# Decoder layer on eight cores: the first value tile of each pair goes to bank T0, ahead of the output's turn, and one output projection goes into the last pair

## The diff under test

Three things change, on TensorE, ScalarE and VectorE alike. The two value tiles of a pair go to T0 and PJ0, before to PJ0 and PJ1. The first of them is projected, and read by ScalarE, ahead of the turn of the output. The output projection of group 2 (pairs 4 and 5) is taken out of pair 6; one half of it is done in pair 7 ahead of the contributions, the other behind them, and VectorE adds the halves ahead of the state sums and behind them.

```diff
+        VALUES_BANKS = (T0, PJ0)
+        PROJECT_LATE = 2
...
 # TensorE
+            def project_late(u):
+                if u == 0:
+                    evacuated_last(T1)
+                    pe.wait_ge(w_lo_done, OUT1 + 1)
+                pairs = slice(2 * PROJECT_LATE, 2 * PROJECT_LATE + 2)
+                token_major(PJ[u], tb, (wout_hi[:, pairs], wout_lo[:, pairs]), u)
...
                     project_qk(p + 1, 0)
+                else:
+                    project_late(0)
                 contributions(p)
                 if not last_pair:
                     project_qk(p + 1, 1)
+                else:
+                    project_late(1)
+                for g, t in values_in(p)[:1]:
+                    pe.wait_ge(w_lo_done, (VG01, VG1, VG2, VG3)[g] + 1)
+                    values_gate(g, t, VALUES_BANKS)
                 if p >= 1:
                     turn_og(p - 1)
-                for g, t in values_in(p)[:1]:
-                    pe.wait_ge(w_lo_done, (VG01, VG1, VG2, VG3)[g] + 1)
-                    values_gate(g, t, PJ)
                 claim(OA)
...
                 for g, t in values_in(p)[1:]:
-                    values_gate(g, t, PJ)
+                    values_gate(g, t, VALUES_BANKS)
...
-                if p >= 2 and p % 2 == 0:
+                if p >= 2 and p % 2 == 0 and p // 2 - 1 != PROJECT_LATE:
                     evacuated_last(T1)
                     out_project(p // 2 - 1, PJ)
...
 # ScalarE
+                for g, t in values_in(p)[:1]:
+                    values_gate(g, t, VALUES_BANKS)
                 if p >= 1:
                     high(T1, tb_hi[:, (p - 1) % 2, :])
-                for g, t in values_in(p):
-                    values_gate(g, t, PJ)
+                for g, t in values_in(p)[1:]:
+                    values_gate(g, t, VALUES_BANKS)
...
 # VectorE
                 mask()
+                if p == PAIRS - 1:
+                    add_projected(0, PJ0, xw).then_inc(evacuated[PJ0], 1)
                 sum_states()
+                if p == PAIRS - 1:
+                    add_projected(1, PJ1, xw).then_inc(evacuated[PJ1], 1)
...
-                if p >= 2 and p % 2 == 0:
+                if p >= 2 and p % 2 == 0 and p // 2 - 1 != PROJECT_LATE:
```

## The program it belongs to

```python
def _L0_attn_ref(x, w_qkv, w_gate, w_out):          # T=512, DIM=256, H=16, D=64
    qkv = (x @ w_qkv).reshape(b, t, 3, H, D)
    q, k, v = (qkv[:, :, 0], qkv[:, :, 1], qkv[:, :, 2])
    gate = jax.nn.sigmoid((x @ w_gate).reshape(b, t, H, D))
    q = jax.nn.elu(q) + 1.0
    k = jax.nn.elu(k) + 1.0
    k_cum = jnp.cumsum(k, axis=1)
    kv = jnp.cumsum(k[..., None, :] * v[..., :, None], axis=1)
    numerator = jnp.einsum('bthj,bthij->bthi', q, kv)
    denominator = jnp.einsum('bthj,bthj->bth', q, k_cum)
    out = numerator / (denominator[..., None] + 1e-06)
    out = out * gate
    return out.reshape(b, t, H * D) @ w_out
...
x = _layernorm(x + _L0_attn_ref(x, ...), axis=-1)
x = _layernorm(x + _L0_xattn_ref(x, ctx, ctx, ...), axis=-1)   # softmax attention, 16 heads of 16
x = _layernorm(x + _L0_ffn_ref(x, ...), axis=-1)               # a linear map through an FFT
```

## Baseline

| what | before |
|---|---|
| median of 3 runs | 218.33 us (217.31 to 218.56) |
| the profiled execution: span of its slowest core | 216.2 us |
| spans of its 8 cores | 211.5 to 216.2 us |
| granted TensorE clock, mean of each core | 0.992 to 1.000 |
| TensorE busy | 191.0 us (88%) |
| VectorE busy | 146.2 us (68%) |
| ScalarE busy | 109.7 us (51%) |
| shares of the chain that ended last | TensorE 61%, VectorE 26%, DMA 5%, ScalarE 3% |

### Its profile

One profiled execution on the slowest core, in us unless ns is written; L12 is line 12 of the kernel. 1 busy time (PEld: TensorE's weight loads), 2 busy tenths in 40 slices (PEclk: granted clock), 3 DMA queues, 4 the chain that ended last, 5 costly groups with the idle time before them and its releaser, 6 DMA issues.

```text
span 216.2 us, 3792 instructions; the slowest of 8 cores (211.5 to 216.2 us)
## 1 busy us (share of the span) xinstructions
PE 191.0 (88%) x1436; PEld 142.7 (66%) x1436; DVE 146.2 (68%) x355; ACT 109.7 (51%) x223; POOL 29.1 (13%) x31
## 2 busy tenths in 40 slices
PE   0298999999999999999988997989999999999960
PEld 0276888787796979878977985744544444755740
DVE  0505756887866677686778575899787897462373
ACT  2409956456425452352401534657768676585432
POOL 8100292000000660000000030570000000000000
PEclk9999999999999999999999999999999999999997
DMA  2992089200020399106000015022100000000002
GB/s 53 314 250 112 0 216 309 87 3 2 9 91 0 70 122 127 73 3 235 8 5 0 0 46 103 0 63 58 30 1 5 2 2 4 1 0 3 0 0 97
DMA packets 9057, 13.51 MB, mean 62 GB/s; under 512 B 1232, under 2 KB 6032, under 8 KB 9040
## 3 DMA queue, kind: packets, MB, share of 16 engines
q1 hardware_dynamic: 8480, 12.88, 24.0%
q0 software_dynamic: 128, 0.26, 0.4%
q10 hardware_dynamic: 432, 0.13, 0.3%
HBM read 9.57 MB, written 0.52 MB: 47 GB/s over the span
## 4 chain that ended last, share of the span: by engine, by line
PE 61%; DVE 26%; DMA 5%; ACT 3%; issue 3%; DVEq 0%; SPq 0%; ACTq 0%
PE ps_PJ L329 20%; DVE rowmax L1059 13%; PE ps_OA L615 5%; PE ps_S L329 4%; PE ps_S L408 4%; PE ps_T L329 4%; DMA arena<-in_w_vg 3%; PE ps_OA L442 3%; PE ps_OB L442 3%; DVE state L931 3%; PE ps_OB L421 2%; DMA arena<-arena 2%; PE ps_T L414 2%; PE ps_OB L439 2%; DVE arena L920 2%
## 5 line engine op out<-in xcount | busy, mean ns | idle before, releaser
L1059 DVE TENSOR_REDUCE rowmax<-ps_S 128x1 f32<-128x512 f32 x43 | 28.1, 682 | 5.1 <-PE ps_S L581 3.9
L865 ACT ACTIVATE arena<-ps_T 128x512 f32<-128x512 f32 x33 | 18.7, 604 | 3.6 <-PE ps_T L604 3.5
L581 PE MATMUL ps_S<-keys_area,arena 96*128 96x512 bf16 x43 | 16.1, 382 | 0.9 <-DMA arena<-arena 0.4
L736 ACT ACTIVATE arena<-ps_PJ 128x512 f32<-128x512 f32 x16 | 9.7, 606 | 13.2 <-PE ps_PJ L329 13.2
L604 PE MATMUL ps_T<-arena,keys_area 98*128 98x256 bf16 x86 | 15.8, 273 | 0.3 <-ACT arena L865 0.3
L1059 DVE TENSOR_REDUCE rowmax<-ps_PJ 128x1 f32<-128x512 f32 x21 | 14.3, 682 | 2.1 <-PE ps_PJ L581 1.6
L329 PE MATMUL ps_PJ<-ta_hi,wqk_hi 128*128 128x512 f32 x32 | 14.1, 439 | 0.9 <-DVE wqk_lo L915 0.9
L920 DVE SCALAR_TENSOR_TENSOR arena<-arena 128x512 f32<-128x512 f32 x16 | 11.1, 692 | 4.3 <-ACT arena L737 4.1
L615 PE MATMUL ps_OA<-arena,v 128*32 128x256 f32 x176 | 12.9, 386 | 0.0
L329 PE MATMUL ps_PJ<-ta_hi,wqk_lo 128*128 128x512 f32 x32 | 12.6, 394 | 0.0
L329 PE MATMUL ps_PJ<-ta_lo,wqk_hi 128*128 128x512 f32 x32 | 12.6, 392 | 0.0
(11 more groups left out here) (252 smaller groups left out, 518.4 us busy)
## 6 DMA issues: line engine op xcount, KB each, us to landing
keys_area<-arena SPq DMA_DIRECT2D x12, 128.0 KB, 5.7
arena<-arena SPq DMA_DIRECT2D x22, 64.0 KB, 2.7
keys_area<-in_w_vg SPq DMA_DIRECT2D x2, 512.0 KB, 8.4
keys_area<-in_w_qk SPq DMA_DIRECT2D x2, 512.0 KB, 10.0
arena<-in_w_out SPq DMA_DIRECT2D x2, 512.0 KB, 5.8
arena<-in_dft SPq DMA_DIRECT2D x1, 768.0 KB, 5.6
arena<-in_x_turned SPq DMA_DIRECT2D x2, 256.0 KB, 6.4
arena<-in_w_vg SPq DMA_DIRECT2D x2, 256.0 KB, 7.1
```

Source lines behind the costliest of these rows:

```text
L581: pe.matmul(ps[bank][:], qs[0:STACK, h, t * P:(t + 1) * P], ks[0:STACK, h, :], start=True, stop=True).then_inc(full_dve[bank], 1)
L736: act.activation(e_part[:, side, :], ps[PJ[side]][:], ACT.Exp)
L865: act.activation(probs[n % 3][:, 2 * jj:2 * jj + 2, :], ps[bank][:].rearrange("p (h t) -> p h t", h=2), ACT.Exp).then_inc(evacuated[bank], 1)
L1059: dve.tensor_reduce(dst, ps[bank][:], X, ALU.max).then_inc(evacuated[bank], 1)
```

## On the chip

The edit saved 1.4% of the run time.

| what | before | after |
|---|---|---|
| median, same comparison | 217.82 us (217.1 to 218.56, 4 runs) | 214.13 us (213.06 to 214.35, 4 runs) |
| ratio | | 0.9862 (95% interval 0.9824 to 0.99) |
| profiled execution: time, span of the slowest core | span 216.2 us | 214.35 us, span 212.6 us |
| spans of the 8 cores | 211.5 to 216.2 us | 208.9 to 212.6 us |
| first pair's scores to the end of the span, median of 8 cores | 185.7 us | 182.0 us |

The kernel is faster by 1.4% by the ratio. The two medians lie 3.7 us or 1.7% apart, a quotient of 0.983, which is inside the interval. The spans of the cores differ by several microseconds, but nearly all of that lies ahead of the first pair's scores, which start anywhere between 26.0 and 30.4 us before and between 26.8 and 30.6 us after. Measured from those scores to the end, the eight cores of either kernel agree within 0.5 us.

What follows compares the result with a forecast made beforehand. TensorE was taken to set the pace through the eight pairs. Gains of 1.7 us (waits in pairs 1 to 5) and 1.1 us (moved projection) summed to 2.8 us, or 215.5 us, range 214.3 to 217.0.

Steps and rivals of the forecast that it cites:

- The five waits of 0.33 us: Pairs 1 to 5: TensorE waits 0.33 us for PJ0 before the first value tile; all 1.7 us counted as gained.
- T0 is free long before that: Pairs 1 to 5: only the keys' copy held T0, so the first value tile can start straight behind the key projection.
- VectorE's idle stretches should take up the later low part: Pairs 1 to 5: turn, low part and VectorE's work behind it come over a microsecond later; VectorE's idle time absorbs that.
- The projection, 2.8 us out of pair 6: Pair 6 loses the 2.80 us output projection; its 1.40 us halves go where TensorE waits in pair 7.
- The last pair lengthened by 1.7 us: Pair 7: gating starts near 117.6, not 115.89, 1.7 us later, leaving 1.1 of the projection's 2.80 us.
- the additions end before the low part: Pair 7: VectorE's two additions, 0.64 us each, were said to end before the gating's start near 117.6.
- The way to the other side: VectorE's order delays five pairs by 0.6 us, last pair gains nothing: 219.6 us; chance of slower by over 0.5%: 0.05.

## Review

### Why the prediction was right in direction and near in size, and where its terms missed

**What made the kernel faster.** TensorE sets the pace in this stage, and it waits less, in two places that were measured apart. From the first pair's scores to the end, the kernel before took 185.7 us. With the value tiles' new banks and order alone it took 183.4, since TensorE no longer waited in pairs 1 to 4 for the bank of the first tile; with the output projection moved alone it took 184.2, since half of those 2.8 us fell into waits of the last pair. Together that is 3.7 us, and the whole change measured 3.7 (ratio 0.9862, interval 0.9824 to 0.99; medians 217.82 and 214.13 us).

**The total.** The forecast was a gain of 2.8 us, to 215.5 us from 218.33, or a ratio of 0.987. The measured ratio of 0.9862 would make it 215.3. The medians of the comparison show a larger gain, 3.7 us, as the marks in the traces do; the 0.9 us over the forecast are 0.6 in the waits and 0.3 in the last pair, both below. The median of 214.13 us lies 0.2 us under the range's lower end of 214.3, and the kernel before came out 0.5 us under the 218.33 that the forecast started from.

**The five waits of 0.33 us, counted as 1.7 us: mis-sized, and counted once too often.** Pairs 1 to 4 gained 0.58 us each, 2.3 in all, and pair 5 nothing. The idle column runs from the recorded end of one operation to the start of the next. Where nothing holds the value tile behind the output's turn, it starts 0.25 us before the turn's recorded end, and a wait takes that overlap away too: 0.33 + 0.25 = 0.58. The starts tell it whole: the tile started 0.93 us behind the turn's start before, and 0.35 with only the bank changed. The Trainium skill, "Perfetto Trace Analysis", section "Tensor Engine Instruction (MATMUL, LD_WEIGHTS)", says that a matmul's recorded end is estimated and not observed; by that rule, the idle time behind one is an estimate as well, and this trace agrees: 0.33 us of it stood for 0.58.

**"T0 is free long before that" (the first value tile's new bank): held.** The bank alone did it. With the tile in T0 and the turn left in front of it, as before the change, the four pairs gained the same 2.3 us. Moving the tile ahead of the turn added nothing there and cost 0.6 us in pair 5. The Trainium skill's page "Perfetto Trace Analysis", section "Optimization Strategy", says that the same gap, coming back on the engine that should be saturated, can mean too little PSUM for the next tile; this case fits, with the gap five times before and gone once a bank that stood free was used.

**"VectorE's idle stretches should take up the later low part": held for VectorE, and missed what hangs on it.** None of pairs 1 to 4 was lengthened by its gating or mask; all four gained. But the last weights' transfer is issued only behind that low part, and ScalarE waits for the transfer ahead of the copy of pair 5's keys. TensorE came 2.3 us earlier there, the transfer 1.0; the 0.71 us that the copy had had in hand were used up and TensorE waited 0.6 us. That cancelled pair 5's gain. Putting the turn first again brought pair 5 from 11.32 to 10.69 us and the kernel to 212.53 us; putting ScalarE's split of these weights behind the copy did the same, 212.5 us (ratios to before 0.978 and 0.9781, intervals 0.9746 to 0.9813 and to 0.9816). The forecast looked only at places where TensorE already waited, and before the change it didn't wait here.

**The projection, 2.8 us out of pair 6: held,** 2.80 us in the trace.

**The last pair lengthened by 1.7 us: 1.4 measured.** The way was right in its steps: first half, contributions, second half, turn, high part on ScalarE, low part on VectorE, gating on VectorE. The gating started 6.82 us behind the pair's scores where the forecast had 7.06 (117.6 - 110.54). Almost all of the 0.24 us between lies in the last step. The forecast's own sum ends at 117.47 and was set at "near 117.6", and it counts the low part's recorded 0.69 us, where the gating starts 0.61 behind the low part's start. Ahead of that two misses cancel: the first half started 0.25 us earlier than forecast, 1.39 us behind the scores against 1.64, since the forecast's start was the recorded end of the keys' turn ahead of it, and the contributions followed 1.57 us behind it and not 1.40; the low part started at 6.21, forecast 6.24.

This way was not the only one. VectorE, with pair 6's gating, the mask, two additions and the state sums in a row, reached the low part at the same moment. Leaving the additions out (1.3 us of VectorE) gave 9.58 us from the pair's scores to the turn of the gated output's second half; cutting the second half of the projection to two matmuls (1.1 us of TensorE) gave 9.58; the change itself 9.58. Either way alone would have cost the same. The forecast's sentence that the additions end before the low part is true by nothing: the second one ended as the low part began.

**The way to the other side,** a delay of 0.6 us in five pairs through VectorE's order, did not come about; only pair 5 was delayed, and by way of a transfer and ScalarE.

### What to carry to other kernels

Size a TensorE wait by the distance between the starts of the matmuls around it, with and without the wait, and not by the idle column; and start no step of a sum at a recorded end. Before counting a repeated gain on every repeat, look in each one at what stands next to late by other engines' programs: a transfer that hangs on work you delay while its consumer comes earlier loses on both sides. Where a free bank is at hand, change the bank alone first and keep the order, as the order may carry a dependence that no wait in the trace shows yet. And where two queues end together, a knock-out of each alone brings nothing. That alone could also mean a third cause; here the traces decide it, since without VectorE's additions the low part waited 1.18 us for ScalarE's high part, and with TensorE's part cut the high part lay ready 1.2 us ahead.

### What the runs showed of the hardware

The stretches repeat far more closely than the kernel's time: pair 1 took 11.25 to 11.27 us on all eight cores before and 10.67 or 10.68 after, while the start of the first scores, behind the first transfers and splits of weights, moved over 4 us from core to core. So a difference of half a microsecond, lost in a comparison whose interval is 0.8% wide, can be read off between two marks in the traces. The exception is the stretch that hangs on a transfer: pair 5 took 11.17 to 11.60 us on the eight cores after, and 10.69 on all of them once the copy no longer stood behind the transfer.

Recorded ends lie past the next start on two engines: 0.16 us between the value tile's matmuls (67.23 + 0.39 against 67.46), 0.25 between the turn and the tile behind it, and 0.09 between VectorE's second addition and the low part (111.42 + 0.69 against 112.02).
